# Fewer self-waits on VectorE, and the softmax's maximum and shift as two planned steps

## The edit

Three things are changed. First, the end of a VectorE step no longer waits for itself: `tell` becomes `sign`, which only raises the signal, and a reader of the result on VectorE waits for that signal where it reads (`x_before`, `tmp_free`, `logits_ready`, `heads_ready`, `slots_ready`). In `stats` and `rope` waits between instructions that don't depend on each other go too (`link.mark`, `all_but`), and `rc` has two places. Second, `soft` becomes `peak` (the maximum, into one of three places of `mx`) and `soft` (the shift), two steps of the plan that other steps may stand between. Third, the costs of the VectorE parts in the planner are lowered, and the order is planned anew, with new priority tables. To make room in SBUF, `dt_u` and `dt_e` now lie in `ex`. The instructions themselves, their shapes and the work of the other engines are as before.

```diff
                 out += [("spread", a, s, units[n][0]), ("scores", a, s, units[n][0])]
-            out.append(("soft", a, s, *units[n]))
+            out += [("peak", a, s, *units[n]), ("soft", a, s, *units[n])]
...
     if kind == "stats":
-        return [(V, 1.3), (G, 2.0)]
+        return [(V, 1.06), (G, 2.0)]
...
     if kind == "rope":
-        return [(P, pe(wide, 2)), (V, 0.65 + 0.0036 * wide)]
+        return [(P, pe(wide, 2)), (V, 0.53 + 0.003 * wide)]
     if kind == "values":
-        return [(P, pe(D, NB) + 0.04), (V, 0.72)]
+        return [(P, pe(D, NB) + 0.04), (V, 0.6)]
...
-    if kind == "soft":
-        return [(V, 2.52 if t.own else 1.67)]
+    if kind in ("peak", "soft"):
+        return [(V, 1.15 if t.own else 0.73)]
...
     if kind == "regroup":
-        return [(P, 0.11 * t.quads + 0.09), (V, 0.62)]
+        return [(P, 0.11 * t.quads + 0.09), (V, 0.5)]
...
-        return [(P, pe(D, NB) + 0.07), (V, 0.72)]
+        return [(P, pe(D, NB) + 0.07), (V, 0.61)]
     return {
...
-LATE = {P: 0.2, V: 0.0, A: 0.11, G: 0.0, Y: 0.0}
+LATE = {P: 0.2, V: 0.08, A: 0.11, G: 0.0, Y: 0.0}
...
         return [(None, ("spread", *args), None), (None, (t.project, a, s, "q"), None)]
+    if kind == "peak":
+        n = units.index(args[2:])
+        return [(None, ("scores", *args[:3]), None)] + ([(V, ("soft", a, s, *units[n - 3]), V)] if n >= 3 else [])
     if kind == "soft":
         n = units.index(args[2:])
-        return ([(None, ("scores", *args[:3]), None)]
+        return ([(None, ("peak", *args), None)]
                 + ([(V, ("turn", a, s, units[n - 3][0], 2 * units[n - 3][1] + 1), P)] if n >= 3 else []))
     if kind == "turn":
         n = units.index((args[2], args[3] // 2))
...
-LEAD = 4.9515
-PHASES = (0.1943, 0.25, 0.3744, 0.4275, 0.2653)
-STAY = 68.3104
+LEAD = 8.3747
+PHASES = (0.1943, 0.2887, 0.3744, 0.4275, 0.2653)
+STAY = 69.0598
...
-        mx = sb("mx", [128, S, 8])
-        rc = sb("rc", [128, 16])
+        mx = sb("mx", [128, S, 3, 8])
+        rc = sb("rc", [128, 2, 16])
...
-        dt_u, dt_e, dt_p = (Ring([sb(f"{name}{s}", [128, NB * HM]) for s in range(S)]) for name in ("dt_u", "dt_e", "dt_p"))
+        dt_p = Ring([sb(f"dt_p{s}", [128, NB * HM]) for s in range(S)])
+        dt_u, dt_e = (Ring([ex[s][:].rearrange("p b e -> p (b e)")[:, n * NB * HM:(n + 1) * NB * HM] for s in range(S)]) for n in range(2))
...
+        maxima_ready = Signal("maxima_ready", "peak", V)
...
             def __call__(self, ins):
+                self.mark(ins)
+                self.eng.wait_ge(self.sem, self.n)
+
+            def mark(self, ins):
                 self.n += 1
                 ins.then_inc(self.sem, 1)
-                self.eng.wait_ge(self.sem, self.n)
+
+            def all_but(self, n):
+                self.eng.wait_ge(self.sem, self.n - n)
 
         def now(pl, step):
 
@@ -1535,6 +1385,11 @@
         def in_order(g, p):
 
             return g * PAIRS + p + 1
+
+        def sign(ins, signal, *own):
+
+            assert (signal.kind, *own) == here[1]
+            ins.then_inc(signal.sem, 1)
 
         def tell(eng, ins, signal, *own):
 
...
@@ -2057,6 +1912,19 @@
             link = Link(dve, dve_link)
             v_ = nc.vector
 
+            x_before = {1: (x_updated, 0), 2: (x_updated, 1), 3: (mlp_added,), 4: (x_updated, 2), 6: (x_updated, 3),
+                        NORM_RMS: (combined,), 8: (mamba_added,), NORM_LAST: (x_updated, 5)}
+
+            def tmp_free(step):
+
+                if ropes_before[step]:
+                    dve.wait_ge(rope_ready.sem, ropes_before[step])
+
+            ropes_before, n = {}, 0
+            for step in pl.order[V]:
+                ropes_before[step] = n
+                n += step[0] == "rope"
+
             for step in pl.order[V]:
                 now(pl, step)
                 kind, args = step[0], step[1:]
...
@@ -2075,12 +1943,15 @@
                         dve.wait_ge(rows_in[s], 16 * halves_to(FIRST, s))
                     if n == NORM_KV:
                         dve.wait_ge(contexts[s], 16 * (s // S + 1))
+                    if n in x_before:
+                        signal, *of = x_before[n]
+                        dve.wait_ge(*signal(*of, s))
                     for b in range(NB):
-                        i = v_.bn_stats(st[s][0:m, b, :], src[0:m, b, :])
-                    link(i)
+                        link.mark(v_.bn_stats(st[s][0:m, b, :], src[0:m, b, :]))
                     for b in range(NB):
+                        link.all_but(NB - 1 - b)
                         i = v_.bn_aggr(mv[s][0:m, b, :], st[s][0:m, b, :])
-                    tell(dve, i, variance, n, s)
+                    sign(i, variance, n, s)
                 elif kind == "rope":
                     a, s, what = args
                     t, keys = of_attention(a)
@@ -2096,10 +1967,11 @@
 
                     def table(name):
                         return K(name)[:, 0:m].unsqueeze(1).broadcast_to([128, NB, m])
-                    link(v_.scalar_tensor_tensor(by_batch(dst[:]), by_batch(p), C(bias), table("cos"), ALU.add, ALU.mult))
+                    link.mark(v_.scalar_tensor_tensor(by_batch(dst[:]), by_batch(p), C(bias), table("cos"), ALU.add, ALU.mult))
+                    tmp_free(step)
                     link(v_.scalar_tensor_tensor(by_batch(tmp[:]), by_batch(bank(pl, step, 1)), C(bias + "r"), table("sin"),
                                                  ALU.add, ALU.mult))
-                    tell(dve, v_.tensor_tensor(dst[:, 0:NB * m], dst[:, 0:NB * m], tmp[:, 0:NB * m], ALU.add),
+                    sign(v_.tensor_tensor(dst[:, 0:NB * m], dst[:, 0:NB * m], tmp[:, 0:NB * m], ALU.add),
                          rope_ready, *args)
                 elif kind == "values":
                     a, s = args
@@ -2112,21 +1984,31 @@
                     if t.slot != ATT[a - 1].slot:
                         link(i)
                         i = v_.memset(heads[:, :, t.width:t.width + 1], 1.0)
-                    tell(dve, i, values_ready, a, s)
+                    sign(i, values_ready, a, s)
+                elif kind == "peak":
+                    a, s, b, h = args
+                    t, keys = of_attention(a)
+                    unit = ("soft", *args)
+                    dve.wait_ge(*scores_made(a, s, b))
+                    old = pl.earlier(unit, 3)
+                    if old:
+                        dve.wait_ge(*scores_shifted(*old[1:]))
+                    lo = pl.banks["scores", a, s, b][2 * h]
+                    tile = ps[:, lo:lo + 2, 0:4 * keys].rearrange("p c (h k) -> p c h k", h=4)
+                    sign(v_.tensor_reduce(mx[:, s % S, pl.slot(unit, 3), :], tile, AX.X, ALU.max, negate=True), maxima_ready, *args)
                 elif kind == "soft":
                     a, s, b, h = args
                     t, keys = of_attention(a)
-                    dve.wait_ge(*scores_made(a, s, b))
-                    m = mx[:, s % S, :]
+                    dve.wait_ge(*maxima_ready(*args))
+                    m = mx[:, s % S, pl.slot(step, 3), :]
                     lo = pl.banks["scores", a, s, b][2 * h]
                     tile = ps[:, lo:lo + 2, 0:4 * keys].rearrange("p c (h k) -> p c h k", h=4)
-                    link(v_.tensor_reduce(m, tile, AX.X, ALU.max, negate=True))
                     old = pl.earlier(step, 3)
                     if old:
                         for q in range(2):
                             dve.wait_ge(*shifted_turned(*old[1:4], 2 * old[4] + q))
                     dst = shifted[s][pl.slot(step, 3)][:, 0:8 * keys].rearrange("p (c h k) -> p c h k", c=2, h=4)
-                    tell(dve, v_.tensor_tensor(
+                    sign(v_.tensor_tensor(
                         dst, tile, m.rearrange("p (c h) -> p c h", c=2).unsqueeze(3).broadcast_to([128, 2, 4, keys]),
                         ALU.add), scores_shifted, *args)
                 elif kind == "regroup":
@@ -2134,11 +2016,14 @@
                     t, keys = of_attention(a)
                     dve.wait_ge(*regrouped(a, s, b))
 
+                    n = pl.ordinal[V, step]
+                    if n > 2:
+                        dve.wait_ge(heads_ready.sem, n - 2)
                     tile = p[:, 0:t.heads * 32].rearrange("p (h w) -> p h w", w=32)
-                    link(v_.reciprocal(rc[:, 0:t.heads], tile[:, :, t.width]))
-                    tell(dve, v_.tensor_tensor(xh[s][:, b, :].rearrange("p (h w) -> p h w", w=t.width),
+                    link(v_.reciprocal(rc[:, n % 2, 0:t.heads], tile[:, :, t.width]))
+                    sign(v_.tensor_tensor(xh[s][:, b, :].rearrange("p (h w) -> p h w", w=t.width),
                                                tile[:, :, 0:t.width],
-                                               rc[:, 0:t.heads].unsqueeze(2).broadcast_to([128, t.heads, t.width]),
+                                               rc[:, n % 2, 0:t.heads].unsqueeze(2).broadcast_to([128, t.heads, t.width]),
```

(82 more changed lines are left out.)

814 lines of the change are left out of this document (290 added, 524 removed).

## What the kernel has to compute

```python
def _attn(q, k, v, causal):
    s = jnp.einsum('blhd,bmhd->bhlm', q, k)
    ...
    p = jax.nn.softmax(s, axis=-1)
    return jnp.einsum('bhlm,bmhd->blhd', p, v)
...
x = _L0_xattn_ref(x, ctx_1024, ...)   # causal self-attention and cross-attention (16 heads, rope), MLP 128-512-128
x = _L1_xattn_ref(x, ctx_1024, ...)   # self- and cross-attention (16 heads), 8 experts of 128-512-128, top 2
x = _L2_xattn_ref(x, ctx_1024, ...)   # Mamba2 block (conv, scan, gate), then cross-attention of 8 heads
x = _L3_xattn_ref(x, ctx_1024, ...)   # cross-attention with a mask of pairs, 16 heads, layer norm
```

## Baseline

| | before |
|---|---|
| time, median of 3 runs | 3510.59 us (3506.89 to 3513.57) |
| time of the profiled execution | 3499.64 us |
| its span | 3497.9 us |
| granted TensorE clock, mean | 0.961 |
| TensorE busy | 3111.9 us, 89% |
| VectorE busy | 2614.2 us, 75%, 5408 instructions |
| ScalarE busy | 2165.1 us, 62% |
| GpSimd busy | 1244.4 us, 36% |

### One profiled run, no edit

One profiled execution on the slowest core, in us unless ns is written; L12 is line 12 of the kernel. 1 busy time (PEld: TensorE's weight loads), 2 busy tenths in 40 slices (PEclk: granted clock), 3 DMA queues, 4 the chain that ended last, 5 costly groups with the idle time before them and its releaser, 6 DMA issues.

```text
span 3497.9 us, 85604 instructions
## 1 busy us (share of the span) xinstructions
PE 3111.9 (89%) x30064; PEld 2233.0 (64%) x30064; DVE 2614.2 (75%) x5408; ACT 2165.1 (62%) x4391; POOL 1244.4 (36%) x1615
## 2 busy tenths in 40 slices
PE   6899887999998799999998779999999869998897
PEld 3566664766765576676676567766676647865665
DVE  7877877677588776777878877677777877458775
ACT  2466654767765566666776556666677647764554
POOL 3122334122326642222232664213213475235532
PEclk9999998999998899999999899999999979999998
DMA  8002222402202321211100141210110124510000
GB/s 341 2 1 89 83 100 76 123 18 68 70 25 60 93 66 43 70 32 36 36 22 26 53 112 42 70 48 18 43 46 17 41 78 127 148 50 26 21 1 13
DMA packets 211904, 212.84 MB, mean 61 GB/s; under 512 B 51808, under 2 KB 155168, under 8 KB 211232
## 3 DMA queue, kind: packets, MB, share of 16 engines
q1 hardware_dynamic: 203296, 190.58, 18.3%
q0 software_dynamic: 8192, 16.79, 1.7%
HBM read 135.98 MB, written 71.30 MB: 59 GB/s over the span
## 4 chain that ended last, share of the span: by engine, by line
PE 56%; DVE 24%; ACT 7%; issue 5%; POOL 3%; DMA 2%; SPq 2%; DVEq 0%; ACTq 0%; POOLq 0%
PE ps L1741 14%; PE ps L1753 7%; PE ps L1731 7%; DVE mx L2123 5%; PE ps L1761 4%; DVE pr L2129 3%; PE ps L1700 3%; PE ps L1726 3%; PE ps L1823 2%; DVE kx L2272 2%; PE ps L1773 2%; ACT pt L1967 2%; DVE kx L2129 2%; PE ps L1814 2%; PE ps L1709 2%
## 5 line engine op out<-in xcount | busy, mean ns | idle before, releaser
L1967 ACT ACTIVATE pt<-ps 77x512 f32<-77x512 f32 (+1 forms) x1408 | 768.0, 591 | 251.1 <-PE ps L1741 248.3
L2123 DVE TENSOR_REDUCE mx<-ps 128x8 f32<-128x616 f32 (+1 forms) x704 | 671.6, 954 | 299.2 <-PE ps L1731 281.5
L2380 POOL TENSOR_TENSOR kx<-kT,in_tiles 128x308 f32<-128x308 f32 (+1 forms) x384 | 314.3, 818 | 794.7 <-PE ps L1731 680.8
L1976 ACT ACTIVATE og<-ps 128x256 f32<-128x256 f32 x704 | 269.9, 385 | 479.0 <-PE ps L1753 476.4
L1741 PE MATMUL ps<-k_sb,pr 128*77 128x128 f32 (+1 forms) x3776 | 524.2, 282 | 42.2 <-DVE pr L2129 32.2
L1741 PEld LDWEIGHTS ps<-k_sb,pr 128*77 128x77 f32 (+1 forms) x3776 | 415.1, 146 | 147.3 <-issue 80.6
L2129 DVE TENSOR_TENSOR pr<-ps,mx 128x616 f32<-128x616 f32 (+1 forms) x472 | 450.3, 954 | 16.2
L1753 PE MATMUL ps<-pt,v 77*16 77x128 f32 (+2 forms) x11264 | 444.4, 277 | 15.6 <-ACT pt L1967 12.8
L1731 PE MATMUL ps<-kx,qT 32*128 32x308 f32 (+2 forms) x2816 | 355.6, 539 | 24.5 <-ACT pt L1967 12.7
L1753 PEld LDWEIGHTS ps<-pt,v 77*16 77x16 f32 (+2 forms) x11264 | 249.9, 97 | 179.2 <-issue 104.0
L2348 POOL TENSOR_SCALAR dt_p<-mv 128x4 f32<-128x4 f32 (+1 forms) x144 | 35.0, 243 | 897.2 <-DVE mv L2082 895.8
(11 more groups left out here) (205 smaller groups left out, 5346.9 us busy)
## 6 DMA issues: line engine op xcount, KB each, us to landing
w_up<-weights SPq DMA_DIRECT2D x160, 256.0 KB, 2.9
w_down<-weights SPq DMA_DIRECT2D x160, 256.0 KB, 2.8
sent<-block_hid SPq DMA_DIRECT2D x42, 512.0 KB, 8.4
made<-block_hid SPq DMA_DIRECT2D x42, 512.0 KB, 10.1
block_rows<-sent SPq DMA_DIRECT2D x160, 64.0 KB, 1.9
b_down<-expert_b SPq DMA_DIRECT2D x160, 64.0 KB, 4.0
made<-block_out SPq DMA_DIRECT2D x160, 64.0 KB, 3.7
cT<-ctx_cols SPq DMA_DIRECT2D x32, 154.0 KB, 3.2
```

The lines of the kernel that those rows point to most:

```text
L1967: go_act(pt[s][0:keys, q % 2, :], p[0:keys, :], ACT.Exp, scale=t.scale).then_inc(probsT_ready.sem, 1)
L1976: go_act(og[:, s % S, 2 * h * L:2 * (h + 1) * L], p[:, 0:2 * L], ACT.Copy)\
L2123: link(v_.tensor_reduce(m, tile, AX.X, ALU.max, negate=True))
L2380: tell(pool, g_.tensor_tensor(spread_keys[s][:, pl.slot(step, 2), 0:4 * keys].rearrange("p (h k) -> p h k", h=4), kT[s][:, b * keys:(b + 1 ...
```

## On the chip

New time over old: 1.0262, so slower.

| | before | after |
|---|---|---|
| time, median | 3506.6 us | 3601.26 us (3591.19 to 3604.06) |
| span of the profiled execution | 3497.9 us | 3597.2 us |
| TensorE busy / idle in the span | 3111.9 / 386.0 us | 3162.0 / 435.2 us |
| VectorE busy | 2614.2 us | 2476.5 us |
| granted TensorE clock, mean | 0.961 | 0.947 |

The changed kernel is slower: the ratio is 1.0262, with an interval of 1.0248 to 1.0276, where 3468 us had been forecast. The medians are over 8 runs of each.

A forecast was written before the change was run, and what follows sets the result against it. The prediction took TensorE to bound the kernel, with VectorE in its way. Half of 64 us from freed waits, 32 us, plus about 10 us for the softmax made about 42 us, so 3468 us, with 3425 to 3515 us for 8 in 10.

The forecast's parts named there:

- VectorE stands in its way with 24% of the chain: Chain of waits: VectorE has 24% of the span, about 840 us, against 56% for TensorE.
- at most 386 us of its idle time: TensorE: busy 3111.9 of 3497.9 us, so at most 386 us of idle time can be won.
- A freed wait is worth 0.11 us where other work is ready: VectorE step ends: no wait for its own last write saves about 0.11 us where other VectorE work is ready.
- Some 580 of them on the chain: VectorE's chain share: some 180 softmax pairs and some 400 ends of steps, 580 times 0.11 us, 64 us.
- half of that counted: Nothing is won where another engine is next on the path, so half is taken, 32 us.
- 10 us for the softmax: Softmax pair: other steps fill the wait between maximum and shift, TensorE's waits for the shift shrink; another 10 us or so.
- waits for the shift that double: TensorE's waits for the shift double in the rival, 55 us more against 32 won; slower had chance 0.15.
- The strongest way to the other side: Rival: new order holds score banks longer between maximum and shift, delaying results TensorE needs; 3535 us, slower at 0.15.

## Review

### Why the prediction was wrong

The kernel became 2.6% slower because its steps are in another, worse order, and not because of the signals and waits that the change puts on VectorE. With the changed VectorE code in the order of the kernel before (the same order on all five engines, the same PSUM banks), the kernel took 3453.5 us against 3500.4, ratio 0.9865 (0.9846 to 0.9885). The changed kernel has the ratio 1.0262. So the new order alone costs 1.0262 / 0.9865, 4.0% or about 140 us, three times the gain. With the old waits put back into the new order the ratio was 1.0575, so the new order loses with either set of waits.

Step by step:

- *TensorE bounds the kernel, and VectorE stands in its way with 24% of the chain.* Right. In the old order the freed waits took VectorE to 13% of the chain, and TensorE's idle time fell from 386.0 to 340.7 us; its waits that VectorE ended fell from 121 to 80 us. The share fell by some 390 us and the time by 50: time that leaves one engine's share of the chain mostly goes to another's. The forecast's "at most 386 us of its idle time" left out that TensorE's busy time moves too, as it did here.
- *A freed wait is worth 0.11 us where other work is ready.* Right: over the sequence maximum, shift, reciprocal, product, `block_out`, the next maximum came after 3.22 us instead of 3.59, with three freed waits, 0.12 us each.
- *Some 580 of them on the chain, half of that counted, and 10 us for the softmax: 42 us.* The size was near for the old order, which measured 47 us (40 to 54 by the interval), but the sum came near it by luck. The 10 us for work between maximum and shift have no part in that, since the pair was together there, so 32 us stand against 47: taking half of 64 us was too careful, and the count of 580 was never checked. In the new order the distance between the two was worth more: with the pair put together again the changed kernel rose from a ratio of 1.0262 to 1.0419.
- *The new order gets no term of its own.* This is the step that failed. The forecast took the old chain, subtracted from it, and assumed that the order around it would stay as good. It entered the order only as a rival, through waits for the shift that double. The waits for the shift stayed nearly as they were (39.3 and 10.4 us, before 32.6 and 22.0). What the runs showed in the place of the missing term is 4.0%, about 140 us, spread over many waits.
- *The strongest way to the other side: banks held longer between maximum and shift.* Wrong in its mechanism: with each maximum put back directly ahead of its shift the changed kernel lost another 1.5% instead of gaining. Its 3535 us were also too little.

Why is the new order worse? A greedy planner chooses each next step by priority tables, and the old tables turn out to be good for one exact set of costs. Multiplying VectorE's costs by 1.01 in the planner, with nothing else touched in the kernel before, took it from 3500 to 3761 us (one run). The 1% is not special: run again with these costs times 0.999 or 1.001, the same planner counts 3562 and 3648 us instead of 3425; neither was measured. The change alters most of these costs, by 2 to 19%, and adds 704 steps. Taken one after another, on the changed code: new costs alone brought the ratio from 0.9865 to 1.0242, maximum and shift as two steps brought it to 1.0618 (one run), and the newly fitted tables brought it back to 1.0262. The new tables thus repair a part of the damage that the new costs and steps do to the old fit. Whether better tables for the new costs exist, no run shows.

Of this the planner itself gives notice: by the end of its own timetable the order of before takes 3425 us and the new one 3572. It counted 28 to 109 us too little in six cases. Between the changed code in the old plan, the changed kernel and the changed kernel with the old tables it counted steps of 147 and 89 us, where the ratios give some 139 and 125. It is no exact measure: the changed code planned with the new costs alone it put 95 us below the changed kernel, and the chip only some 7 us by the ratios. Why that one takes so much longer than counted stays open.

How the time is lost on the chip: between the changed code in the old order and in the new, the span grows by 149.9 us (3447.3 to 3597.2). 94.5 us are more idle time of TensorE (340.7 to 435.2) and 55.4 us more busy time for the same 30064 matmuls (3106.6 to 3162.0), at a mean granted clock of 0.947 instead of 0.962. The busy time is 1.8% longer and the clock 1.6% lower. So more than half of the new idle time ends with VectorE, although VectorE is no busier (2484.7 and 2476.5 us): its steps come in another order, not slower. The loss is spread out but not even. The 10,000th matmul comes 41 us later (at 1153 instead of 1112 us), the 16,000th 48 us (1841 and 1793), the 24,000th 87 us (2758 and 2671), the end 150 us. One stretch of each, first the old order, then the new (us, busy us and instructions of TensorE, its weight loads, VectorE, ScalarE and GpSimd, then the granted clock, DMA share and GB/s):

```profile
2800.00:3150.00 350.00, 314.25 (x2658) 240.40 (x2656) 221.34 (x552) 232.48 (x476) 149.15 (x169) 0.95 0.35 96
```

```profile
2800.00:3150.00 350.00, 289.54 (x2308) 221.84 (x2306) 218.92 (x584) 209.73 (x430) 156.55 (x177) 0.89 0.35 96
```

TensorE is busy for 289.5 us instead of 314.3, VectorE is about equally busy in both, and the clock is 0.89 instead of 0.95. The two are not at the same point of the work, as the new order is some 90 to 110 us behind there. So a worse order was paid twice in this kernel, once in gaps and once in busy time at a lower mean clock. The Trainium skill says on the page "TensorE: Matmul & The Clock Gate", in its Part 1 on the clock gate, that the default state is throttled and that activity releases the throttle. These spans agree in the main: 340.7 us idle go with 0.962, 435.2 with 0.947, and 552.9 us, in the kernel with the costs 1% up, with 0.938. But the sum of the idle time does not settle the clock: the changed code planned with the new costs alone was idle for 433.4 us and had 0.957, and its matmuls took 3142.3 us.

### What to carry to other kernels

When a change to the code comes with a new plan, the plan is a change of its own: run the new code once in the old order, and the two effects come apart (here -1.35% and +4.0%). Where priorities were fitted to a cost model, any correction of the costs, however true, can throw the fit away; first see how far the result moves when a cost moves by 1%, and keep the old order if the new fit doesn't reach it by the planner's own count. Waits of an engine for its own results can be worth removing even when the engine is not the bottleneck, if it holds a good share of the chain (here 24%).

### What the runs showed of the hardware

With no wait between them, VectorE started the next instruction before the last had ended in the profile: `block_out` of 0.41 us was followed by the maximum 0.33 us after its start, and the reciprocal started 1.15 us after the start of a shift of 1.22 us. With a wait in between the next one started some 0.03 us after the end. The Trainium skill's page "VectorE: DVE Perf Modes", section "The DRAIN you can't avoid", reports eight copies that took the same 13.88 us with a semaphore after each and with one after the last only. The same section says that a next instruction that is not held starts earlier; the page's section "Two Vector instructions with no wait between them" calls an instruction held that starts only when every earlier VectorE instruction has finished. In this case the trace agrees with the earlier start: taking waits away, with order and instructions unchanged, took 129.5 us off VectorE's busy time and 1.35% off the kernel's. For this kernel the measurement decides against counting such waits as free.

The same matmuls can take TensorE more busy time in another order. With the instructions and waits of the kernel before, and an order planned with VectorE's costs 1% up, TensorE's busy time grew by 94.6 us, at a granted clock of 0.938 instead of 0.961, and the whole took 7.5% longer (one run).
